# Value products ahead of the first transposition in a relative-attention slot

## What was changed

The call of `weigh` in TensorE's order of a slot is moved from behind the second transposition to between the first product group and the first transposition. All operations, their operands and their waits stay as they are; the other engines' orders are untouched.

```diff
                 products(n, u, 0)
+                if 0 <= n - WL < N:
+                    weigh(n - WL)
                 if 0 <= n - XL < N:
                     turn_probs(n - XL, 0)
                 products(n, u, 1)
                 if 0 <= n - XL < N:
                     turn_probs(n - XL, 1)
-                if 0 <= n - WL < N:
-                    weigh(n - WL)
                 for kind, i, j in side[n]:
```

## The program it belongs to

```python
q, k, v = heads(h @ Wq), heads(h @ Wk), heads(h @ Wv)
r = heads(rel_pos_emb @ Wr)
content = (q + u_bias) @ k.T
position = rel_shift((q + v_bias) @ r.T)
p = softmax((content + position) / sqrt(8))
x = x + (p @ v) @ Wo + bo
```

## Where the time went without the edit

| what | value |
|---|---|
| median of three runs | 4027.37 us |
| profiled execution | 4013.16 us |
| its span in the profile | 4011.3 us |
| TensorE busy | 3449.7 us (86%) |
| VectorE busy | 2295.0 us (57%) |
| ScalarE busy | 1772.1 us (44%) |
| GpSimd busy | 1519.1 us (38%) |
| granted TensorE clock, mean | 0.928 |

### One profiled run, no edit

How to read it: one execution, slowest core, us unless ns; L and a number is a source line. 1 busy time by engine, 2 the same in 40 slices (tenths; PEclk the granted TensorE clock), 3 DMA queues, 4 the chain that set the end, 5 groups by cost and what they waited for, 6 DMA issues and landing times. The chain is left out here.

```text
span 4011.3 us, 100592 instructions
## 1 busy us (share of the span) xinstructions
PE 3449.7 (86%) x40568; PEld 2012.5 (50%) x40568; DVE 2295.0 (57%) x3919; ACT 1772.1 (44%) x3415; POOL 1519.1 (38%) x2567
## 2 busy tenths in 40 slices
PE   6999676979889799789889879988988998899889
PEld 3444554645545356456546535644553654445434
DVE  4333445737444577377567657747755774666533
ACT  2222222535324466366446536635644653455412
POOL 0000002707200377187357628717743770233300
PEclk7999777999979899899989989999998998999899
DMA  1110000101000111111111111101111110677422
GB/s 52 58 49 33 0 0 27 24 19 25 21 1 1 43 31 33 33 34 32 38 29 34 26 39 33 32 30 37 33 32 33 32 32 23 213 241 237 150 73 68
DMA packets 114580, 198.67 MB, mean 50 GB/s; under 512 B 20080, under 2 KB 77744, under 8 KB 110896
## 3 DMA queue, kind: packets, MB, share of 16 engines
q1 hardware_dynamic: 111184, 190.53, 15.7%
q10 hardware_dynamic: 2928, 1.61, 0.1%
HBM read 89.44 MB, written 51.51 MB: 35 GB/s over the span
## 5 line engine op out<-in xcount | busy, mean ns | idle before, releaser
L1075 PE MATMUL psum<-s_wqkv,s_hT 128*128 128x512 f32 x1344 | 717.1, 624 | 102.3 <-DVE s_hT L1365 87.5
L1318 POOL TENSOR_TENSOR s_cs<-s_cs,s_sn 128x512 f32<-128x512 f32 x448 | 569.8, 1274 | 267.9 <-DVE s_sn L1393 264.6
L1346 POOL TENSOR_TENSOR s_qn<-s_cs,s_rn 128x512 f32<-128x512 f32 x448 | 458.2, 1045 | 0.6
L1388 DVE TENSOR_TENSOR s_cs<-psum,s_tab 128x512 f32<-128x512 f32 x448 | 306.6, 684 | 70.0 <-issue 42.3
L1237 ACT ACTIVATE s_sq<-psum 128x512 f32<-128x512 f32 x448 | 267.5, 597 | 162.1 <-PE psum L1075 160.5
L1313 POOL MEMSET s_kT<- 128x256 f32 (+1 forms) x8 | 2.9, 366 | 834.1 <-POOLq L84 834.1
L1075 PEld LDWEIGHTS psum<-s_wqkv,s_hT 128*128 128x128 f32 x1344 | 215.7, 198 | 183.7 <-DVE s_hT L1365 94.4
L1393 DVE TENSOR_TENSOR s_sn<-psum,s_tab 128x512 f32<-128x512 f32 x448 | 305.0, 681 | 0.0
L1114 PE MATMUL psum<-s_kT,s_qT 64*32 64x64 f32 (+1 forms) x13312 | 230.5, 232 | 85.6 <-issue 78.0
L1398 DVE TENSOR_REDUCE s_ss<-s_sq 128x8 f32<-128x512 f32 x448 | 302.9, 676 | 0.0
L1272 ACT ACTIVATE s_va<-psum 64x256 f32<-64x256 f32 x768 | 288.9, 376 | 14.7 <-PE psum L1075 8.0
(11 more groups left out here) (369 smaller groups left out, 7174.9 us busy)
## 6 DMA issues: line engine op xcount, KB each, us to landing
rel_d<-s_raw SPq DMA_DIRECT2D x64, 768.0 KB, 4.1
s_vb<-s_va SPq DMA_DIRECT2D x576, 65.0 KB, 2.0
s_rel<-rel_d SPq DMA_DIRECT2D x64, 512.0 KB, 5.4
s_cb<-comb_d SPq DMA_DIRECT2D x18, 1024.0 KB, 5.9
s_wqkv<-in_l_wqkv SPq DMA_DIRECT2D x7, 1536.0 KB, 6.4
s_vb<-s_va SPq DMA_DIRECT2D x48, 130.0 KB, 2.3
s_vb<-s_va SPq DMA_DIRECT2D x192, 32.5 KB, 1.8
s_wo<-in_l_wo SPq DMA_DIRECT2D x7, 512.0 KB, 6.9
```

Of the source, the lines that this page charges most:

```text
L1075: pe.matmul(psum[:, bank, :], hT[:, b % 2, cols(t, P)], wqkv[:, cols(kind * G + g, BANK)], start=True, stop=True).then_inc(sem(name), 1)
L1318: pool.tensor_tensor(cs[:, kind, u % 3, :], cs[:, kind, u % 3, :], sn[:, kind, u % 2, :], ALU.add).then_inc(sem(name), 1)
L1346: pool.tensor_tensor(qn[:, kind, u % 2, :].rearrange("p (h d) -> p h d", h=8), cs[:, kind, u % 3, :].rearrange("p (h d) -> p h d", h=8), o ...
L1388: dve.tensor_tensor(cs[:, kind, u % 3, :].rearrange("p (h d) -> p h d", h=8), x, over(tab[:, t, 2 * kind, :], [0, 8], [1, DH]), ALU.mult)
```

## Timing with the edit

Slower: a run takes 0.93% more time than it did.

The change makes the kernel slower: a median of 4067.5 us (4042.76 to 4089.99, 11 runs) against 4023.52 us (4011.95 to 4048.56, 11 runs), a ratio of 1.0093 with a 95% interval of 1.0063 to 1.0122, that is 25 to 49 us. The profiled execution after spans 4062.4 us.

What follows compares the result with a forecast made beforehand. TensorE was taken to bound the relative attention stage (277.93 of 300 us busy). 34 us lost less 12 us of covered waits gave net +22 us, clock and small waits about cancelling: 4048 us, range 4026 to 4074.

Steps and rivals of the forecast that it cites:

- The full price of the moved products in 58 slots, 0.59 us each, 34 us: TensorE's slots: value products leave the gap before the side task empty, lengthening 58 slots by 0.59 us each, 34 us lost.
- 12 us given back by waits that the moved products cover: TensorE: product group 1's waits for VectorE's copy, 10.9 us, and transposition 0's for kept queries, 3.7 us; 12 us taken.
- net 22 us: Relative attention stage: 34 us lost less 12 us given back, making the kernel 22 us slower.
- The clock, "some us", set off against small waits: Stage with more gaps: a lower granted clock could add some us; small uncredited waits take about as much off.
- small waits of the second product group: TensorE, product group 1: small uncredited waits take off about as much as a lower clock could add.
- The strongest way to the other side: Product group 1's later start clears hidden waits, about 0.4 us every slot, ending at 4028 us; not slower overall 0.05 + 0.44.

## Afterwards

### Why the prediction had the direction and most of the size, and what it left out

The main cause of the measured loss (ratio 1.0093, medians 44 us apart) is that the value products gave up a place that was free of cost. They stood between the second transposition of a slot (one round of TensorE's loop) and its side task (the projection or transposition that ends the slot), and the side task shares a PSUM bank with the transposition, so it has to wait for ScalarE's exponential to empty that bank. With the value products repeated in the old place, in addition to the new one, the way from transposition to side task stayed at 1.51 us: there they cost nothing. A version with the products moved elsewhere, ahead of the second transposition only, lost as much (1.0108), and a version with the change in which other work was put into the gap in half of the slots took only 1.0031 times the time before. The lost place accounts for about 20 of the 46 us by which the stage grew between the two traces, or for 29 us by a fit of the times of 54 runs against their mean clock. The rest, 26 or 17 us, went with a lower granted clock, and why it was lower is open. The Trainium skill's page "PSUM — Partial Sum Buffer", section "PSUM bank collisions raise a hardware error", says that two engines on the same bank and quadrant of partitions at once raise an error, so that semaphores have to keep them apart. The trace agrees with the order, the side task starting 0.06 us after the exponential's end in both kernels, while no run here shows a collision.

**The full price of the moved products in 58 slots, 0.59 us each, 34 us: right.** After the change a slot's way to its first transposition is longer by 0.57 us, unless a wait is covered there, and the profile names a wait of TensorE's matmuls for the exponential ahead of the first side task 59 times in the whole stage, against once before. That is the step that carries the forecast of 4048 us and its direction.

**12 us given back by waits that the moved products cover: about right.** The covered waits did go: 10.9 to 3.8 us for VectorE's copy and 3.7 us to nothing for VectorE's copy of the queries, 10.8 us in sum. They lie in three of every eight slots, which are as long after the change as before (6.28, 6.27 and 4.78 us). In the other five the second product group became shorter by 0.18 us, and ScalarE's copies of that group then stood directly ahead of the exponential, which made the way from transposition to side task longer by 0.14 us. So these slots grew by 0.57 - 0.18 + 0.14 = 0.53 us. Five of them in every eight are 2.7 us, 19 us in the 56 slots ahead of the stage's end. The stage with the products in both places, which has the same slots and little time at the lower clock, is 20 us longer than before. The forecast's net 22 us is that, to within 3 us.

**The clock, "some us", set off against small waits: mis-sized.** This is the step that failed. The forecast put clock and small waits together at nothing (its sum without them is 4049 us). The small waits of the second product group gave about 0.04 us a slot, 0.18 less 0.14. The clock's mean in the stage fell from 0.98 to 0.90, and the time at the 1.2 GHz level rose from about 16 to about 79 us. Against the version with the products in both places, with 0.98 and about 13 us at the lower level, that cost 26 us (379 against 353). The fit puts it at 17 us (2815 us for a whole unit of mean clock, 0.920 against 0.926). So the clock's term measured some 17 to 26 us, as much as the net 22 us of the rest, and the forecast of 4048 us fell 20 us short of 4067.5. The Trainium skill's page "TensorE: Matmul & The Clock Gate", section "A second HAM failure mode: psum-queue depth-cycling", tells of a kernel whose short idle times between groups of matmuls let the clock swing between the two levels. The traces here agree only in part: 0.90 with the gaps open and 0.98 with them filled, but also 0.98 with the gaps open in the version with the products ahead of the second transposition.

**The strongest way to the other side, that a later second product group clears hidden waits of 0.4 us in every slot: did not happen.** (At 58 slots that sum ends at 4026 us, not at the 4028 us stated.) Beside the waits that were credited, 0.18 us a slot was cleared, and most of that was put back at the exponential, as above.

What stays open is why the clock falls in some executions and not in others, and how much of its fall the gaps of the change bring about. The version with the products ahead of the second transposition ran with nearly the same gaps at 0.98 through the stage in one execution (30 us longer, all idle), and had mean clocks over its span from 0.915 to 0.932 in four runs. Its loss is as large as the change's at a mean clock of 0.925 against 0.926 before; its slots are longer, since its products do not cover the waits for VectorE's copies (10.9 us, as before).

### What to carry to other kernels

Before an operation is moved, look at what its old place hides: if the next instruction on its engine waits for something that runs beside it, the operation is free there, and taking it away costs its whole length. Credit the waits that the new place covers, but only as far as the engine that releases the next one can also be earlier: follow the chain one release further. A new gap on TensorE may come with a lower granted clock; here that was worth about as much as the order itself, so give it a term of its own and a wide range.

### What the runs showed of the hardware that was not expected

The granted clock of one and the same stage differed between 0.90 and 0.98 while TensorE's gaps were short in every case: none was longer than 0.9 us in the stage before or after, and TensorE stayed 84% busy (318.02 of 379.00 us) where the clock was 0.90. In that execution it fell to the 1.2 GHz level nine times between 3500 and 3780 us, against three times in the kernel before. With the gaps filled by repeated work, and also with the gaps of 0.7 us at the exponential left open by moving the products ahead of the second transposition, the stage ran at 0.98. The clock is also part of what spreads the runs of one and the same kernel: the change took 4042.76 us at a mean clock of 0.926 and 4089.99 us at 0.913.
